# Biased attention: key and query loads divided by rows into 32, 16 and 6

## The edit

The load of keys for one half (two heads, one quarter of 1024 positions) was two transfers, of 38 and of 16 rows; it becomes three, of 32, 16 and 6 rows. The load of queries for one half was two transfers, of 22 and of 32 rows; it becomes three, of 32, 16 and 6. Each row of a half still comes from the same place and goes to the same place, and the bytes are the same. The 6 auxiliary rows are issued last. The counts that TensorE waits for go from 4 transfers to 6 for a quarter of keys and for a group of queries.

```diff
-        LK, LQ, LR = 4 * 16, 4 * 16, 2 * 16
+        LK, LQ, LR = 6 * 16, 6 * 16, 2 * 16
...
                     for h in range(2):
                         src = k_laid[g * HG + h:(g + 1) * HG:2, :, n].rearrange("a r n -> r a n")
                         at = h * HALF
-                        sp.dma_start(keys[i][at:at + LAID, :, n].bitcast(F32), src).then_inc(k_loaded[i][b], 16)
-                        sp.dma_start(keys[i][at + LAID:at + KROWS, :, n].bitcast(F32),
-                                     src[AUX:AUX + HD0]).then_inc(k_loaded[i][b], 16)
+                        for to, rows in ((AUX, slice(AUX, LAID)), (LAID, slice(AUX, AUX + HD0)), (0, slice(0, AUX))):
+                            sp.dma_start(keys[i][at + to:at + to + rows.stop - rows.start, :, n].bitcast(F32),
+                                         src[rows]).then_inc(k_loaded[i][b], 16)
...
                         src = q_laid[g * HG + h:(g + 1) * HG:2, :, n].rearrange("a r n -> r a n")
                         at = h * HALF
-                        sp.dma_start(quer[g][at:at + AUX + HD0, :, :].bitcast(F32),
-                                     src[0:AUX + HD0]).then_inc(q_loaded[g], 16)
-                        sp.dma_start(quer[g][at + AUX + HD0:at + KROWS, :, :].bitcast(F32),
-                                     src[AUX:LAID]).then_inc(q_loaded[g], 16)
+                        for to, rows in ((AUX + HD0, slice(AUX, LAID)), (AUX, slice(AUX, AUX + HD0)), (0, slice(0, AUX))):
+                            sp.dma_start(quer[g][at + to:at + to + rows.stop - rows.start, :, :].bitcast(F32),
+                                         src[rows]).then_inc(q_loaded[g], 16)
```

## The computation

```python
def _L0_attn_ref(x, W_kqv):          # 16 heads of 16, 4096 positions
    k, q, v = jnp.split(x @ W_kqv, 3, axis=-1)
    rel = (pos[None, :] - pos[:, None]).astype(jnp.float32)
    bias = m[:, None, None] * rel    # m: one slope for each head
    score = jnp.einsum('bhsd,bhnd->bhsn', q, k) / scale + bias[None]
    attn = jax.nn.softmax(score, axis=-1)
    return jnp.einsum('bhsn,bhnd->bhsd', attn, v)
```

## Where the time went without the edit

| What | Value |
|---|---|
| time, median of 3 | 5289.2 us |
| profiled execution: span of the core (its own time is this span; no other is recorded) | 5273.1 us |
| busy in the span: TensorE, VectorE, ScalarE, GpSimd | 90%, 79%, 58%, 21% |
| mean granted TensorE clock | 0.953 |
| attention stage, roughly | 207 us to 2994 us of the span |
| maxima on VectorE (L956) | 2048 of 1223 ns, 2474.7 us |
| exponentials on ScalarE (L821) | 4096 of 595 ns, 2230.6 us |
| three matmul groups of the stage (L1007, L1023, L1038) | 1474.0, 1513.3 and 1312.1 us |
| key loads: 256 of 304 KB and 256 of 128 KB | no landing time given |
| mean DMA rate over the span | 80 GB/s |

### Profiler output for the unedited kernel

One profiled execution on the slowest core, in us unless ns is written; L12 is line 12 of the kernel. 1 busy time (PEld: TensorE's weight loads), 2 busy tenths in 40 slices (PEclk: granted clock), 3 DMA queues, 4 the chain that ended last, 5 costly groups with the idle time before them and its releaser, 6 DMA issues. The chain is left out here.

```text
span 5273.1 us, 101047 instructions
## 1 busy us (share of the span) xinstructions
PE 4750.9 (90%) x39176; PEld 2433.6 (46%) x39176; DVE 4145.9 (79%) x5059; ACT 3061.5 (58%) x5260; POOL 1117.5 (21%) x1152
## 2 busy tenths in 40 slices
PE   5579999999999999999999988558999969999998
PEld 3223333333333333333333356435666646666666
DVE  4489999999999999999999233377765447877877
ACT  1138888888888888888888712112222225555554
POOL 0000011202112021121211220254420004344443
PEclk8669999999999999999999999879999979999999
DMA  5434422322222222222221127632210030110100
GB/s 181 132 98 138 138 87 88 97 76 82 85 72 81 74 84 77 70 85 72 85 75 55 36 83 237 206 94 74 61 50 9 3 130 24 30 29 25 30 27 18
DMA packets 236953, 421.64 MB, mean 80 GB/s; under 512 B 36745, under 2 KB 141210, under 8 KB 236432
## 3 DMA queue, kind: packets, MB, share of 16 engines
q1 hardware_dynamic: 189680, 341.85, 21.0%
q0 software_dynamic: 30048, 66.76, 4.1%
q10 hardware_dynamic: 16896, 8.39, 0.7%
HBM read 324.51 MB, written 129.17 MB: 86 GB/s over the span
## 5 line engine op out<-in xcount | busy, mean ns | idle before, releaser
L956 DVE TENSOR_REDUCE attn_mpart<-attn_ps_max 128x2 f32<-128x1024 f32 x2048 | 2474.7, 1223 | 94.8 <-PE attn_ps_max L1007 85.1
L821 ACT ACTIVATE attn_probs<-attn_ps_exp 128x512 f32<-128x512 f32 x4096 | 2230.6, 595 | 411.0 <-PE attn_ps_exp L1023 331.3
L1007 PE MATMUL attn_ps_max<-attn_keys,attn_quer 54*128 54x512 f32 x4096 | 1474.0, 461 | 104.5 <-DVE attn_mpart L956 62.4
L1023 PE MATMUL attn_ps_exp<-attn_quer,attn_keys 54*128 54x512 f32 x4096 | 1513.3, 448 | 21.8 <-DMA attn_quer<-m_rows 20.7
L1038 PE MATMUL attn_ps_out<-attn_probs,attn_vals 128*32 128x256 f32 x16384 | 1312.1, 392 | 9.8 <-ACT route_o L826 9.2
L1023 PEld LDWEIGHTS attn_ps_exp<-attn_quer,attn_keys 54*128 54x128 f32 x4096 | 620.0, 185 | 860.1 <-ACT attn_probs L821 769.3
L1038 PEld LDWEIGHTS attn_ps_out<-attn_probs,attn_vals 128*32 128x32 f32 x16384 | 323.6, 108 | 750.8 <-issue 416.4
L1007 PEld LDWEIGHTS attn_ps_max<-attn_keys,attn_quer 54*128 54x128 f32 x4096 | 589.5, 189 | 169.7 <-DVE attn_mpart L956 106.0
L577 POOL DMA_INDIRECT x_rows<-route_pay,route_now x256 | 252.3, 985 | 431.7 <-DMA x_rows<-route_pay,route_now 359.5
L1576 POOL DMA_INDIRECT ra_rows<-y_rows,slots x256 | 255.5, 998 | 316.2 <-DVE ra_total L1743 244.5
L1707 ACT ACTIVATE ra_row<-ra_psS 128x512 f32<-128x512 f32 x112 | 66.9, 597 | 369.9 <-PE ra_psS L1628 369.9
(11 more groups left out here) (367 smaller groups left out, 5394.2 us busy)
## 6 DMA issues: line engine op xcount, KB each, us to landing
attn_keys<-k_laid SPq DMA_DIRECT2D x256, 304.0 KB
attn_vals<-v_aug SPq DMA_DIRECT2D x128, 512.0 KB, 16.1
attn_keys<-k_laid SPq DMA_DIRECT2D x256, 128.0 KB
x_rows<-attn_zeros POOLq DMA_DIRECT2D x16, 1280.0 KB, 10.4
exp_x<-x_rows SPq DMA_DIRECT2D x64, 320.0 KB
exp_w1w<-in_w SPq DMA_DIRECT2D x64, 256.0 KB
y_rows<-exp_y SPq DMA_DIRECT2D x64, 256.0 KB
q_laid<-proj_parts SPq DMA_DIRECT2D x32, 256.0 KB
```

Source lines behind the costliest of these rows:

```text
L821: act.activation(probs[k % 2][:, j, :], ps_exp[bank_of(g, n)][:, :], ACT.Exp).then_inc(exp_done, 1)
L956: dve.tensor_reduce(mpart[i][:, kb, TC * pair + tile::TC * NPR], ps_max[buffer][:, :, :], AX, ALU.max).then_inc(unit_read, 1)
L1007: mm = pe.matmul(ps_max[buffer][:, h, :], quer[at % NG][half(h), pair, tile * P:(tile + 1) * P], keys[at % 2][half(h), pair, kb * CH:(kb + ...
L1023: pe.matmul(ps_exp[bank_of(g, n)][:, :], keys[g % 2][half(h), pair, k * P:(k + 1) * P], quer[g][half(h), pair, :], start=True, stop=True). ...
```

## Timing with the edit

Faster: a run takes 0.65% less time than it did.

The kernel takes 5245.38 us after the change (median of 6 runs, 5239.22 to 5258.33) and 5283.73 us before it (median of 6 runs, 5276.71 to 5293.48). The ratio is 0.9935, with a 95% interval from 0.992 to 0.9949: faster by 27 to 42 us of 5283.73. The span of the profiled execution goes from 5273.1 to 5242.4 us, by 30.7 us.

What follows compares the result with a forecast made beforehand. The prediction took the attention's steady part as bound by TensorE and VectorE, with loads hidden, so only the stage's start gains: 5289 - 8 - 20 = 5261 us, range 5246 to 5275.

Steps and rivals of the forecast that it cites:

- The first term: At the attention stage's start, TensorE's wait for the first quarter of keys (208.99 to 227.40 us) shortens by about 8 us.
- The second term: Before the first score, TensorE's 20.74 us idle for the first maxima, stored late by SyncE's held queue, vanishes: 20 us.
- The way to a slower kernel: In each step, eight more key issues of about 0.3 us lie on SyncE's in-order queue's path: 5338 us, slower chance 0.03.

## Looking back

### Why the prediction was right

**The main cause.** The kernel is 34 us faster by all runs, and 28.67 us of it stand at the start of the attention stage, where TensorE's first score matmul comes that much sooner. The large key transfer goes from 38 rows to 32 and is then spread over all DMA engines: while the first keys load, the DMA share goes from 0.18 to 1.05 and the rate from 61 to 187 GB/s. With as many transfers in the same order, but of 34 rows in place of 32, the share was 0.19 and the time did not move (ratio 0.9997). The Trainium skill ("DMA: Bandwidth & Descriptors", section "Why a DMA increments its semaphore by 16 and not by 1") says that a transfer runs on the largest number of engines, at most 16, that divides its slowest dimension on both sides: that is 2 engines for 38 rows and for 34, and 16 for 32 and for 16. The traces agree. In their packet records from 227 to 253 us, SyncE's queue before has exactly 2 packets in flight for 86% of the time, and 80% with 34 rows; after, it never has fewer than 15. (The forecast read the share of 0.18 as about 3 of 16 engines. It is the mean of 2 engines most of the time and of short bursts on many.)

The numbers of packets agree as well. If each transfer adds one packet for every engine that it uses, 2 engines for 38 and for 34 rows, 16 for 32 and for 16, 11 for 22, 6 for 6 and 4 for 4 give 5824 packets more for the change and 1728 more with 34 rows. The queue's packets went from 189680 to 195504 and to 191408, by exactly these numbers. With 16 engines for the 22 rows of the queries it would be 5504 for the change; so it is not merely that transfers of more than 32 rows spread badly.

**Where it counts.** The forecast said that only the start of the attention stage can gain, since TensorE and VectorE are full afterwards. That held. Counted from the stage's first issue, the first score matmul comes after 103.19 us in place of 131.86, 28.67 us sooner. From that matmul to the stage's end (the first matmul after it) there are 2659.83 us in place of 2659.34; the lines of that next matmul, first before, then after, are:

```profile
2998.61 1.94 PE L1293 MATMUL disp_psA<-ident,route_o 128*128 128x128 f32 x16 [1.73 <-PEq L55]
```

```profile
2971.98 1.94 PE L1292 MATMUL disp_psA<-ident,route_o 128*128 128x128 f32 x16 [1.73 <-PEq L55]
```

With only the loads ahead of the loop divided, and those of the 31 later steps as before, the kernel was 27 us faster (18 to 36), and the first score came after 103.17 us: the same gain within its interval.

**The first term**, a sooner first quarter of keys, was put at 8 us. The first matmul comes 12.26 us after the first issue in place of 19.99: 7.73 us. With that quarter alone divided the kernel was 9 us faster (2 to 17). The working behind the 8 us does not come out as it was told: from a wait of 18.4 us, counted from the first key issue, 8 us of transfer and 4 us of issue leave 6.4. Counted from the stage's first issue, 20.0 us ahead of the matmul, they leave 8.

**The second term**, TensorE's idle time before the first score, where it waits for the first row maxima to go through memory, was put at 20 us. It is gone: 28.67 - 7.73 = 20.94 us, for 20.74 us of idle time. Its mechanism was told by half. The forecast named the late issue: SyncE's in-order queue, held 6 to 7 us by each pair of key transfers, reached the store of these maxima to memory at 316.62 us, 13.6 us after VectorE had the maxima (302.79 + 0.21):

```profile
302.79 0.21 DVE L876 STREAM_TRANSPOSE attn_mturned<-attn_mrows 128x32 f32<-128x32 f32 x1
```

The larger half is the store itself, 16 KB, which took 18.5 us to land and takes 1.4 us now. The forecast had no price for it and let the store and its reload fit into the work done ahead. An estimate from these rows: the sooner issue alone would have left 20.74 - 13.6, about 7 us of idle time, and the sooner landing alone about 4. That all of it went was owed to both, and the second was not foreseen. With only the first quarter divided the store was issued before TensorE ran out of work, landed after 16.9 us, and TensorE still waited 19.49 us. The packet records before show what it waited for: half of the store's 128 packets end by 320.7 us and the other half only from 335.7 to 336.6 us, and from 321 to 335 us its queue has no more than 2 packets in flight for 96% of the time, nearly all of 4096 bytes, which is the size of the keys' and the values' packets. So half of the store stood behind what a few engines still had to work off. How much of that was keys and how much the three value loads of 512 KB is not told apart.

**The way to a slower kernel** was that the eight more key issues of each step lie on the path. They do not: from the first score to the stage's end the time is the same in the profiled pair, though every step but the last two loads keys. SyncE's queue has room. In the kernel after, a step's six key issues for a quarter take 2.35 us, and the next six begin 19.75 us after them:

```profile
337.52 2.35 SPq L693 DMA_DIRECT2D attn_keys<-k_laid  x6
...
357.27 2.46 SPq L693 DMA_DIRECT2D attn_keys<-k_laid  x6
```

At the start 24 key issues take 10.13 us, about 0.4 us each; before, about every second one was held, mostly for about 6 us.

**The sum.** 28 us were forecast, 5261 us; the start of the stage shows 28.67, and the times of all runs 34 us (27 to 42). The median after, 5245.38 us, lies just under the low end of the stated range, 5246, but the forecast started from 5289.2 us, and the six runs before have 5283.73. The few us between 28.67 and 34 aren't explained by a row. In the profiled pair the stage begins 1.55 us later, and what follows the attention is 4.1 us shorter (2270.4 against 2274.5 us), in code that the change doesn't touch. The run with the first loads alone divided shows how much that part differs between executions: 2286.6 us. The attention from the first score on differs too, from 2659.3 to 2668.2 us over the six profiled executions, so that a gain or loss of a few us in the later steps would not be seen.

**Queries.** With the queries as before and the keys alone divided, the first score came after 102.59 us, and the kernel was 25 us faster (16 to 34). So the queries' division did nothing that can be seen at the start.

### What to carry to other kernels

Look at the DMA share and the GB/s of the windows in which an engine waits for a load, before the amount of bytes: here a low share (0.18) beside an issuing queue that was held for about 6 us at a time meant badly spread transfers, and the number of rows in their outermost dimension was the thing to change (38 into 32 and 6). A slow transfer can cost more than its own wait, since what is issued behind it on the same queue is issued later and lands later, even 16 KB (18.5 us in place of 1.4). So price both the issue and the landing of the small transfer that the next stage waits for. Where loads are hidden in the steady part, as here, their gain is one at the start; size it by the idle times in front of the first matmuls.

### What the runs showed of the hardware

The spread transfers take more of the DMA engines' time for the same bytes. In the steady window from 500 to 1000 us the rate is 107 GB/s before and 104 after, but the share goes from 0.34 to 0.47. Over the execution the queue's packets took this much of 16 engines (the third part of the profile's page; packets, MB, share; before, then after):

```profile
q1 hardware_dynamic: 189680, 341.85, 21.0%
```

```profile
q1 hardware_dynamic: 195504, 341.87, 28.6%
```

By these two rows, an engine moves about 19 GB/s while it is busy before and 14 after (estimates). In the packet records from 227 to 253 us a packet of 4096 bytes takes 162 ns in the median before, with mostly 2 in flight, and 333 ns after, with 15 or more. What slows them is not shown. A higher DMA share was here no sign of more work or of a slower kernel. The values, whose loads the change doesn't touch, land sooner nevertheless (last number: median us to landing; before, then after):

```profile
attn_vals<-v_aug SPq DMA_DIRECT2D x128, 512.0 KB, 16.1
```

```profile
attn_vals<-v_aug SPq DMA_DIRECT2D x128, 512.0 KB, 6.5
```
